# Weights staged in two buffers, low parts in three pieces, and two splits of the last layer moved

## The chip, the cores and the metric

One Trainium2 chip, eight cores, the same program on each; every core computes two of the sixteen graphs. The metric is the device time of the slowest core in microseconds, the median of several executions. TensorE is PE, VectorE is DVE, ScalarE is ACT, GpSimd is POOL in the profile; SP issues all DMAs here.

## What is computed

```python
h = jnp.maximum(_layernorm(x, axis=-1), 0.0)      # x: (16, 512, 384), adj: (16, 512, 512)
x = x + _L0_gnn_ref(h, adj, ...)                  # two layers
h = jnp.maximum(_layernorm(x, axis=-1), 0.0)
x = x + _L1_gnn_ref(h, adj, ...)                  # one layer
...
# a layer of L0
m_left = jnp.einsum('bsh,oh->bso', h, W_left[l])
m_right = jnp.einsum('bsh,oh->bso', h, W_right[l])
u_left = jnp.einsum('bih,bjh->bij', h, m_left) / temper
u_right = jnp.einsum('bih,bjh->bij', h, m_right) / temper
u = u_left * adj_tri + u_left * diag_mask + u_right * jnp.swapaxes(adj_tri, 1, 2)
delta_exp_u = jnp.exp(u) * adj
attention = delta_exp_u / (jnp.sum(delta_exp_u, axis=2, keepdims=True) + 1e-10)
ctx = jnp.matmul(attention, jnp.einsum('bsh,oh->bso', h, W_lin[l]) + b_lin[l])
h = jax.nn.relu(_layer_norm(ctx, ln_a[l], ln_b[l]))
# the layer L1: softmax of h h^T / sqrt(d) times adjacency, normalised, then three
# value matrices (left of, on and right of the diagonal), layer norm, relu
```

## The kernel before

**Precision.** Every operand of a matmul is split into a rounded high part and the rest, its low part, and each product is three matmuls (high x high, high x low, low x high; `mm3`, lines 676 to 678). ScalarE writes the high parts, VectorE or GpSimd the low ones (original minus high part).

**Steps.** A step s stands for one layer of one graph: s = 0 and 1 are L0's first layer for the core's two graphs, 2 and 3 its second layer, 4 and 5 the layer L1. Arrays are 128 partitions by blocks: 4 row blocks (NB) of a graph, 3 feature chunks (NC). For s < 4 a step is: mixed keys `ml` and `mr` (the features times the left and right weight, tile `mix`), scores by row block (`edge_scores_first`, `edge_scores`), VectorE's mask (`mask_of`), ScalarE's exponential (`exp_of`), the product with the adjacency (`weights_of` on GpSimd, `weight_by_dve` on VectorE for three blocks), its split into `d_hi` and `d_lo`, the values `hl`, and context(s), the weighted sum. context(s) is normalised (`edge_rows`, `edge_scale`, `residual`) and the result, `xhat`, is transposed by PE (`transposes(s + 2)`) into the features of step s + 2. PE runs the steps interleaved: context(s - 1) stands among the matmuls of step s, context(2) between `ml` and `mr` of step 3. After step 3's values (`hl`) PE does `edge_scores(3, 2)`, `transposes(4)`, `edge_scores(3, 3)`, `values(4, "hl")` and context(3).

**Order.** Nothing schedules: each engine's block is its instruction list, in the order of the code, and engines meet at semaphores. PE's results go round four PSUM banks (`ring`, in the order of `ring_jobs`); `wait_bank` holds PE until the job four places back has been read out. So `context(3)` needs the low parts of `values(4, "hl")`, which VectorE takes (L1208).

**Weights.** Nine matrices of 384x384, numbered n = 3 * (s // 2) + slot; 6, 7 and 8 are those of L1. Each is loaded (`load_w`, 576 KB) into a staging buffer, rounded by ScalarE into `w_hi` (`split_w`, L449, 128x1152) and subtracted by GpSimd into `w_lo` (`split_w`, L362, 128x1152); both have three slots, so weight n takes the place of n - 3. The first three have a staging buffer each; from n = 3 on all use `w_stage[0]`, and load n waits for the low part of n - 1:

```python
if n >= 3:
    sp.wait_ge(w_lo_done, 1 if n == 3 else n)
```

PE waits for a weight's low part before its first use:

```python
def wait_weight(s, slot):
    pe.wait_ge(w_lo_done, w_number(s, slot) + 1)
```

**Places of the splits.** In step 3 ScalarE rounds weight 6 behind the rows of context(2) (`context_rows`, L544) and the first `mr` tile, and weight 7 behind `shared_norms(2)` (L548); GpSimd subtracts 6 ahead of its part of the normalisation (`scale_and_shift`, L395 and L397) and 7 behind it. Weight 8 follows step 3. At the same place VectorE normalises context(2): a chain of 128x4 instructions (`rsqrt`, L970 to L977; `link` and `steps` make each wait for the one before), interleaved with the low parts of `mr` (L1201), then `residual` (L1065, L1071, L995) with `mask_of(3, 0)` in it, then `pre_scale` with `values_bias`, and `pre_norm(4)` (L1018) writes `xhat`.

**Shared bytes.** The score rows that L1 needs twice (`upper`, L506) lie in `w_stage0`, so ScalarE's first of them waits for all nine low parts. `esum` holds GpSimd's ones.

Of the kernel before, what the change touches and what calls it, by code (L numbers as in the profile page):

```python
# [24 lines left out]
ALU = mybir.AluOpType  # L25
# [81 lines left out]
def gnn_kernel(nc, x_in, adj_in, adjt_in, w_in, vec_in, lnab_in, out):  # L107
    with ExitStack() as ctx:
# [3 lines left out]
        def sem(name):  # L112
# [21 lines left out]
                        for pair in ((mix[:, 0:NB * VW], htb[0][0][:, :]), (mix[:, NB * VW:2 * NB * VW], htb[0][1][:, :])))  # L134
# [15 lines left out]
        w_stage0 = sb("w_stage0", [P, NC, H])  # L150

        w_stage = [w_stage0[:, :, :]] + [r.rearrange("p b s -> p (b s)")[:, 0:NC * H].rearrange("p (c o) -> p c o", c=NC)
                                         for r in (adjt[1][:, :, :], td[:, :, :])]

        upper = [w_stage0[:, :, :].rearrange("p c o -> p (c o)")[:, lo:hi]
                 for lo, hi in ((0, S - P), (S - P, 2 * S - 3 * P))]
        unread = sb("unread", [P, P])
        esum = sb("esum", [P, S])
        pt = sb("pt", [P, 4, H])
# [22 lines left out]
        vec_loaded = [sem(f"vec_loaded{q}") for q in range(2)]  # L182
        w_loaded = [sem(f"w_loaded{q}") for q in range(3)]
        x_loaded = [[sem(f"x_loaded{x}_{b}") for b in range(NB)] for x in range(2)]
# [59 lines left out]
        def bank(name, s, k=0):  # L244
# [3 lines left out]
            return ring[JOBS[name, s, k] % 4]  # L248

        def stage_of(n):  # L250
            return w_stage[n if n < 3 else 0]

# [38 lines left out]
        def _(sp):  # L291
            def load_w(n):
                if n >= 3:

                    sp.wait_ge(w_lo_done, 1 if n == 3 else n)
                sp.dma_start(stage_of(n), w_in[n // 3, n % 3].rearrange("(c p) o -> p c o", p=P)
                             ).then_inc(w_loaded[n if n < 3 else 0], 16)

# [23 lines left out]

            sp.wait_ge(w_lo_done, 2)
            sp.wait_ge(ring_full, job("t", 1, NC - 1))
# [19 lines left out]
        def _(pool):  # L344
            ones = esum[:, 0:P]
            pool.memset(minus_r[:, :].bitcast(F32), -1.0).then_inc(const_done, 1)
# [13 lines left out]
            def split_w(n):  # L360
                pool.wait_ge(w_hi_done, n + 1)
                pool.tensor_tensor(w_lo[:, n % 3, :, :], stage_of(n), w_hi[:, n % 3, :, :].bitcast(F32),  # L362
                                   ALU.subtract).then_inc(w_lo_done, 1)

# [36 lines left out]
            for s in range(4):  # L401
                x = s % 2
                if s > 0:
                    weights_of(s - 1, 2)
                    if s < 3:
                        weights_of(s - 1, 3)
                    weights_lo(s - 1, 2)
                    weights_lo(s - 1, 3)
                if s == 1:
                    split_w(w_number(s + 1, 0))  # L410
                    split_w(w_number(s + 1, 1))
                if s == 3:
                    split_w(w_number(s + 1, 0))
                    for b in SHARED[2]:
                        scale_and_shift(2, b)
                    split_w(w_number(s + 1, 1))
                weights_of(s, 0)
                weights_of(s, 1)
                weights_lo(s, 0)
                weights_lo(s, 1)  # L420
                values_lo(s, "hl", hl_hi[x], hl_lo[x])
                if s == 1:
                    split_w(w_number(s + 1, 2))
            split_w(w_number(4, 2))
            for b in SHARED[3]:
# [16 lines left out]
        def _(act):  # L442
            def split_w(n):
                act.wait_ge(w_loaded[n if n < 3 else 0], 16 if n < 3 else 16 * (n - 1))
                if n >= 3:

                    s = 2 * (n // 3) - 1
                    act.wait_ge(ring_full, job(*[("ml", s, 2), ("mr", s, 2), ("hl", s, 3)][n % 3]))
                act.activation(w_hi[:, n % 3, :, :], stage_of(n), ACT.Copy).then_inc(w_hi_done, 1)  # L449
# [44 lines left out]
            def upper_scores(s, I):  # L494

                if I == 0 and s == 4:

                    act.wait_ge(w_lo_done, 9)
                elif I == 0:

# [3 lines left out]
                else:  # L504
                    act.wait_ge(upper_full, s - 3)
                act.activation(upper[I], score[I][:, (I + 1) * P:S], ACT.Copy).then_inc(upper_copied, 1)  # L506

# [71 lines left out]
            for s in range(4):  # L579
# [7 lines left out]
                if s == 1:  # L587
                    split_w(w_number(s + 1, 0))
                if s == 3:
                    context_rows(2)  # L590
                    mixed_hi_of(s, "mr", range(1))
                    split_w(w_number(s + 1, 0))
                    mixed_hi_of(s, "mr", range(1, NC))
                    shared_norms(2)
                    split_w(w_number(s + 1, 1))
                    exp_of(s, 0)
# [5 lines left out]
                    weight_hi_of(s, 1)  # L602
                    values_hi(s, "hl", hl_hi[x])
                    continue
                mixed_hi_of(s, "mr")
# [68 lines left out]
        def _(pe):  # L674
# [44 lines left out]
            def wait_weight(s, slot):  # L719
                pe.wait_ge(w_lo_done, w_number(s, slot) + 1)  # L720

# [222 lines left out]
        def _(dve):  # L944
# [285 lines left out]
            def mask_of(s, J):  # L1230
# [9 lines left out]
                elif J == 0:  # L1240

                    dve.wait_ge(w_lo_done, 3)
                mark(dve.copy_predicated(right[:, lo:hi], low[:, :].bitcast(I32), left[:, lo:hi]))
# [200 lines left out]
```

## Time and profile before

| | before |
|---|---|
| median of 3 runs | 291.08 us (290.76 to 291.2) |
| the profiled execution | 291.37 us |
| its span on core 0, the slowest | 289.5 us |
| spans of the other cores | 284.9 (core 4) to 289.0 us (core 1) |
| mean granted clock, by core | 0.951 to 0.965 |
| PE busy | 256.6 us, 89% of the span |
| VectorE busy | 181.2 us, 63% |
| ScalarE busy | 115.2 us, 40% |
| GpSimd busy | 108.7 us, 38% |

The span runs from a core's first to its last instruction; the execution's own time is 1.9 us more. "Busy" counts the time in which the engine has an instruction at work; waits are not in it. The granted clock is the share of full speed that PE's clock had. A row of a timeline gives start, duration, engine, line, operation, output <- inputs, shapes, and in brackets how long the engine stood idle before it and what released it.

### The profile page before, as it was taken

The numbers are of one execution on the slowest core, as the hardware profiler recorded it, in microseconds if no ns is written. First come the engines' busy times: TensorE is split into PE (matmuls) and PEld (weight loads), VectorE is DVE, ScalarE is ACT, GpSimd is POOL, SyncE is SP. The second block draws the span as 40 slices with busy tenths as digits, with TensorE's granted clock in tenths as the row PEclk, the third lists the DMA queues.
The fourth block names the chain that finished last, engine by engine and source line by source line (L and its number), as shares of the span: only waits on it lengthen the run. The fifth ranks groups of instructions, "written<-read, shape, count | busy, mean of one in ns | idle before, by whom it ended". The sixth has DMA issues, their size and how long they took to land.

```text
span 289.5 us, 4768 instructions; the slowest of 8 cores (284.9 to 289.5 us)
## 1 busy us (share of the span) xinstructions
PE 256.6 (89%) x1398; PEld 237.4 (82%) x1398; DVE 181.2 (63%) x517; ACT 115.2 (40%) x211; POOL 108.7 (38%) x93
## 2 busy tenths in 40 slices
PE   5489999999999999999998979999999869977900
PEld 5378899889998899998987969999989859967900
DVE  2723564253755334675587978568865893659996
ACT  0453244434375421574334037333467462233220
POOL 2172058533089400295033819503050600233642
PEclk9959999999999999999999989999999997999965
DMA  6994005237101100000003110000000000000023
GB/s 142 304 303 143 0 0 182 57 94 164 44 3 13 69 0 3 0 0 3 0 0 85 37 45 2 1 0 2 0 2 2 0 0 2 0 1 2 13 97 109
DMA packets 8520, 13.93 MB, mean 48 GB/s; under 512 B 688, under 2 KB 6960, under 8 KB 8496
## 3 DMA queue, kind: packets, MB, share of 16 engines
q1 hardware_dynamic: 8496, 13.64, 16.3%
q8 instruction: 12, 0.20, 0.3%
q14 instruction: 12, 0.10, 0.1%
HBM read 12.06 MB, written 1.57 MB: 47 GB/s over the span
## 4 chain that ended last, share of the span: by engine, by line
PE 65%; DVE 16%; issue 9%; DMA 3%; ACT 3%; POOL 2%; DVEq 1%; SPq 1%; ACTq 0%; POOLq 0%
PE ring L676 11%; PE ring L678 11%; PE ring L677 11%; PE score L677 5%; PE score L676 5%; PE score L678 5%; PE ring L732 3%; PE ring L733 3%; PE ring L736 3%; DMA w_stage<-in_w 3%; DVE td L1261 2%; PE ring L825 2%; DVE unread L1262 1%; DVE xres L1071 1%; DVE td L1265 1%
## 5 line engine op out<-in xcount | busy, mean ns | idle before, releaser
L375 POOL TENSOR_TENSOR d_lo<-td,d_hi 128x512 fp32r<-128x512 f32 (+1 forms) x21 | 29.4, 1420 | 41.7 <-ACT d_hi L538 41.7
L381 POOL TENSOR_TENSOR td<-td,adjt 128x512 f32<-128x512 f32 x13 | 17.0, 1320 | 63.7 <-ACT td L487 63.7
L676 PE MATMUL ring<-w_hi,ht_hi 128*128 128x384 f32 x108 | 36.4, 337 | 0.0
L678 PE MATMUL ring<-w_hi,ht_lo 128*128 128x384 f32 x108 | 36.4, 337 | 0.0
L677 PE MATMUL ring<-w_lo,ht_hi 128*128 128x384 f32 x108 | 36.2, 335 | 0.0
L1201 DVE TENSOR_TENSOR mix<-ring,mix 128x512 fp32r<-128x512 f32 x24 | 15.8, 688 | 31.4 <-ACT mix L463 31.4
L676 PE MATMUL score<-ht_hi,mix 128*128 128x256 f32 (+2 forms) x96 | 31.9, 333 | 1.3 <-DVE mix L1201 1.3
L676 PE MATMUL ring<-hl_hi,d_hi 128*128 128x386 f32 x84 | 29.0, 346 | 3.2 <-ACT adjn L560 1.3
L677 PE MATMUL score<-ht_lo,mix 128*128 128x256 f32 (+2 forms) x96 | 31.6, 329 | 0.0
L678 PE MATMUL score<-ht_hi,mix 128*128 128x256 f32 (+2 forms) x96 | 31.4, 327 | 0.0
L362 POOL TENSOR_TENSOR w_lo<-w_stage,w_hi 128x1152 fp32r<-128x1152 f32 x7 | 19.2, 2743 | 31.0 <-ACT w_hi L449 31.0
L678 PE MATMUL ring<-hl_hi,d_lo 128*128 128x386 f32 x84 | 28.7, 342 | 0.0
L677 PE MATMUL ring<-hl_lo,d_hi 128*128 128x386 f32 x84 | 28.7, 341 | 0.0
L538 ACT ACTIVATE d_hi<-td 128x512 fp32r<-128x512 f32 (+1 forms) x24 | 15.7, 667 | 22.8 <-DVE td L1265 14.1
L463 ACT ACTIVATE mix<-ring 128x512 fp32r<-128x512 f32 x24 | 13.5, 599 | 23.7 <-PE ring L678 13.8
L676 PEld LDWEIGHTS score<-ht_hi,mix 128*128 128x128 f32 x96 | 18.5, 192 | 2.9 <-issue 1.6
L678 PEld LDWEIGHTS ring<-w_hi,ht_lo 128*128 128x128 f32 x108 | 20.3, 188 | 0.0
L676 PEld LDWEIGHTS ring<-w_hi,ht_hi 128*128 128x128 f32 x108 | 20.3, 188 | 0.0
L677 PEld LDWEIGHTS ring<-w_lo,ht_hi 128*128 128x128 f32 x108 | 20.3, 188 | 0.0
L676 PEld LDWEIGHTS ring<-hl_hi,d_hi 128*128 128x128 f32 x84 | 16.0, 191 | 4.2 <-issue 4.1
L677 PEld LDWEIGHTS score<-ht_lo,mix 128*128 128x128 f32 x96 | 18.4, 191 | 1.2
L678 PEld LDWEIGHTS score<-ht_hi,mix 128*128 128x128 f32 x96 | 18.3, 191 | 1.2
(169 smaller groups left out, 617.6 us busy)
## 6 DMA issues: line engine op xcount, KB each, us to landing
w_stage<-in_w SPq DMA_DIRECT2D x7, 576.0 KB, 4.2
adjt<-in_adjt SPq DMA_DIRECT2D x2, 1024.0 KB, 8.1
xres<-in_x SPq DMA_DIRECT2D x8, 192.0 KB, 6.5
vec<-in_vec SPq DMA_DIRECT2D x1, 960.0 KB, 7.9
vec<-in_vec SPq DMA_DIRECT2D x1, 768.0 KB, 10.7
out<-xres SPq DMA_DIRECT2D x1, 768.0 KB, 3.5
out<-xres SPq DMA_DIRECT2D x4, 192.0 KB, 2.1
adjt<-in_w SPq DMA_DIRECT2D x1, 576.0 KB, 9.4
```

The costliest lines, as they stand in the source:

```text
L362: pool.tensor_tensor(w_lo[:, n % 3, :, :], stage_of(n), w_hi[:, n % 3, :, :].bitcast(F32), ALU.subtract).then_inc(w_lo_done, 1)
L375: pool.tensor_tensor(d_lo[:, J, 0:w], td[:, J, 0:w], d_hi[:, J, 0:w].bitcast(F32), ALU.subtract).then_inc(weight_lo, 1)
L381: pool.tensor_tensor(td[:, J, 0:S], td[:, J, 0:S], adjt[s % 2][:, J, :], ALU.mult).then_inc(weight_done, 1)
L463: act.activation(hi[:, k, :], bank(name, s, k)[:, :], ACT.Copy).then_inc(mixed_hi, 1)
L538: act.activation(d_hi[:, J, 0:w], td[:, J, 0:w], ACT.Copy).then_inc(weight_hi, 1)
L676: pe.matmul(dst, a[0], b[0], start=start, stop=False)
L677: pe.matmul(dst, a[0], b[1], start=False, stop=False)
L678: return pe.matmul(dst, a[1], b[0], start=False, stop=stop)
L732: pe.matmul(bank(name, s, c)[:, :], w[0], high, start=k == 0, stop=False)
L733: pe.matmul(bank(name, s, c)[:, :], w[1], high, start=False, stop=False)
L736: m = pe.matmul(bank(name, s, c)[:, :], weight(slot, k, c * P, (c + 1) * P)[0], feat(s, k, 0, S)[1], start=False, stop=k == NC - 1)
L1201: dve.tensor_tensor(lo[:, k, :], bank(name, s, k)[:, :], hi[:, k, :].bitcast(F32), ALU.subtract).then_inc(mixed_lo, 1)
```

## The change

- A second staging buffer, `w_stage1`: from weight 3 on, odd ones go to `w_stage[0]`, even ones to `w_stage[3]`; load n (n > 4) waits for the low part of n - 2, load 4 for none.
- GpSimd's subtraction of a weight becomes three of 128x384, one for each chunk; all counts of `w_lo_done` are multiplied by three, and PE still waits for all three pieces.
- Weight 6: ScalarE rounds it ahead of `context_rows(2)`. GpSimd's order is unchanged there.
- Weight 7: ScalarE rounds it behind `values_hi(3, "hl")`, ahead of `exp_of(3, 2)`; GpSimd subtracts it behind `values_lo(3, "hl")`, right ahead of weight 8.
- `upper` and the ones get buffers of their own; ScalarE's wait for all low parts goes.

```diff
--- before.py
+++ after.py
@@ -149,13 +149,13 @@
         td = sb("td", [P, NB, DW])
         w_stage0 = sb("w_stage0", [P, NC, H])
 
+        w_stage1 = sb("w_stage1", [P, NC, H])
         w_stage = [w_stage0[:, :, :]] + [r.rearrange("p b s -> p (b s)")[:, 0:NC * H].rearrange("p (c o) -> p c o", c=NC)
-                                         for r in (adjt[1][:, :, :], td[:, :, :])]
-
-        upper = [w_stage0[:, :, :].rearrange("p c o -> p (c o)")[:, lo:hi]
-                 for lo, hi in ((0, S - P), (S - P, 2 * S - 3 * P))]
+                                         for r in (adjt[1][:, :, :], td[:, :, :])] + [w_stage1[:, :, :]]
+
+        upper = [sb(f"upper{I}", [P, S - (I + 1) * P]) for I in range(2)]
         unread = sb("unread", [P, P])
-        esum = sb("esum", [P, S])
+        all_ones = sb("all_ones", [P, P])
         pt = sb("pt", [P, 4, H])
 
         bias_rows = sb("bias_rows", [P, 3, H], F32R)
@@ -180,7 +180,7 @@
 
         const_done = sem("const_done")
         vec_loaded = [sem(f"vec_loaded{q}") for q in range(2)]
-        w_loaded = [sem(f"w_loaded{q}") for q in range(3)]
+        w_loaded = [sem(f"w_loaded{q}") for q in range(4)]
         x_loaded = [[sem(f"x_loaded{x}_{b}") for b in range(NB)] for x in range(2)]
         adj_loaded = [sem(f"adj_loaded{x}") for x in range(2)]
         w_hi_done = sem("w_hi_done")
@@ -247,8 +247,15 @@
                 return score[k]
             return ring[JOBS[name, s, k] % 4]
 
+        def stage_number(n):
+            return n if n < 3 else 3 * (1 - n % 2)
+
         def stage_of(n):
-            return w_stage[n if n < 3 else 0]
+            return w_stage[stage_number(n)]
+
+        def stage_loads(n):
+
+            return 16 * (1 if n < 3 else (n + 1) // 2 if n % 2 else n // 2 - 1)
 
         def w_number(s, slot):
             return 3 * (s // 2) + slot
@@ -290,11 +297,12 @@
         @block.sync
         def _(sp):
             def load_w(n):
-                if n >= 3:
-
-                    sp.wait_ge(w_lo_done, 1 if n == 3 else n)
+                if n == 3:
+                    sp.wait_ge(w_lo_done, NC)
+                elif n > 4:
+                    sp.wait_ge(w_lo_done, NC * (n - 1))
                 sp.dma_start(stage_of(n), w_in[n // 3, n % 3].rearrange("(c p) o -> p c o", p=P)
-                             ).then_inc(w_loaded[n if n < 3 else 0], 16)
+                             ).then_inc(w_loaded[stage_number(n)], 16)
 
             def load_adj(x):
                 sp.dma_start(adjt[x][:, :, :], adjt_in[x].rearrange("(b p) s -> p b s", p=P)).then_inc(adj_loaded[x], 16)
@@ -320,7 +328,7 @@
             sp.dma_start(lnab[:, :, :], lnab_in).then_inc(vec_loaded[0], 16)
             load_w(3)
 
-            sp.wait_ge(w_lo_done, 2)
+            sp.wait_ge(w_lo_done, NC * 2)
             sp.wait_ge(ring_full, job("t", 1, NC - 1))
             load_adj(1)
             load_w(4)
@@ -342,7 +350,7 @@
 
         @block.gpsimd
         def _(pool):
-            ones = esum[:, 0:P]
+            ones = all_ones[:, :]
             pool.memset(minus_r[:, :].bitcast(F32), -1.0).then_inc(const_done, 1)
             pool.memset(ones, 1.0).then_inc(pool_chain, 1)
             pool.memset(ident[:, :], 0.0).then_inc(pool_chain, 1)
@@ -359,8 +367,9 @@
 
             def split_w(n):
                 pool.wait_ge(w_hi_done, n + 1)
-                pool.tensor_tensor(w_lo[:, n % 3, :, :], stage_of(n), w_hi[:, n % 3, :, :].bitcast(F32),
-                                   ALU.subtract).then_inc(w_lo_done, 1)
+                for k in range(NC):
+                    pool.tensor_tensor(w_lo[:, n % 3, k, :], stage_of(n)[:, k, :], w_hi[:, n % 3, k, :].bitcast(F32),
+                                       ALU.subtract).then_inc(w_lo_done, 1)
 
             def values_lo(s, name, hi, lo, ks=range(NB)):
                 for k in ks:
@@ -413,7 +422,6 @@
                     split_w(w_number(s + 1, 0))
                     for b in SHARED[2]:
                         scale_and_shift(2, b)
-                    split_w(w_number(s + 1, 1))
                 weights_of(s, 0)
                 weights_of(s, 1)
                 weights_lo(s, 0)
@@ -421,6 +429,7 @@
                 values_lo(s, "hl", hl_hi[x], hl_lo[x])
                 if s == 1:
                     split_w(w_number(s + 1, 2))
+            split_w(w_number(4, 1))
             split_w(w_number(4, 2))
             for b in SHARED[3]:
                 scale_and_shift(3, b)
@@ -441,7 +450,7 @@
         @block.scalar
         def _(act):
             def split_w(n):
-                act.wait_ge(w_loaded[n if n < 3 else 0], 16 if n < 3 else 16 * (n - 1))
+                act.wait_ge(w_loaded[stage_number(n)], stage_loads(n))
                 if n >= 3:
 
                     s = 2 * (n // 3) - 1
@@ -493,17 +502,14 @@
 
             def upper_scores(s, I):
 
-                if I == 0 and s == 4:
-
-                    act.wait_ge(w_lo_done, 9)
-                elif I == 0:
+                if I == 0 and s == 5:
 
                     act.wait_ge(score_full, count(4, NB - 1))
                 if I == 0:
                     act.wait_ge(score_full, count(s, 0))
                 else:
                     act.wait_ge(upper_full, s - 3)
-                act.activation(upper[I], score[I][:, (I + 1) * P:S], ACT.Copy).then_inc(upper_copied, 1)
+                act.activation(upper[I][:, :], score[I][:, (I + 1) * P:S], ACT.Copy).then_inc(upper_copied, 1)
 
             def max_diag(s):
 
@@ -587,12 +593,10 @@
                 if s == 1:
                     split_w(w_number(s + 1, 0))
                 if s == 3:
+                    split_w(w_number(s + 1, 0))
                     context_rows(2)
-                    mixed_hi_of(s, "mr", range(1))
-                    split_w(w_number(s + 1, 0))
-                    mixed_hi_of(s, "mr", range(1, NC))
+                    mixed_hi_of(s, "mr")
                     shared_norms(2)
-                    split_w(w_number(s + 1, 1))
                     exp_of(s, 0)
                     pre_norm(4, xhat)
                     exp_of(s, 1)
@@ -601,6 +605,7 @@
                     weight_hi_of(s, 0)
                     weight_hi_of(s, 1)
                     values_hi(s, "hl", hl_hi[x])
+                    split_w(w_number(s + 1, 1))
                     continue
                 mixed_hi_of(s, "mr")
                 if s == 1:
@@ -717,7 +722,7 @@
                 pe.wait_ge(ht_lo_done, count(s, k, NC))
 
             def wait_weight(s, slot):
-                pe.wait_ge(w_lo_done, w_number(s, slot) + 1)
+                pe.wait_ge(w_lo_done, NC * (w_number(s, slot) + 1))
 
             def mix_keys(s, name, slot):
                 wait_weight(s, slot)
@@ -1239,7 +1244,7 @@
                     dve.wait_ge(*weight_split(s - 1, J))
                 elif J == 0:
 
-                    dve.wait_ge(w_lo_done, 3)
+                    dve.wait_ge(w_lo_done, NC * 3)
                 mark(dve.copy_predicated(right[:, lo:hi], low[:, :].bitcast(I32), left[:, lo:hi]))
                 if J > 0:
                     dve.scalar_tensor_tensor(t[:, 0:lo], left[:, 0:lo], ROOT_H, adjt[x][:, J, 0:lo], ALU.mult, ALU.mult)
```

On ScalarE, the part from the fourth step's mixed keys (`mix`, three `ml` tiles) to the split of weight 8. Rows of `w_hi` are the splits, `xhat<-ring` the rows of context(2), `td<-td` the exponentials. Before:

```order
37 L463 ACTIVATE mix<-ring 128x512 x3
38 L544 ACTIVATE xhat<-ring,small 128x384 x4
39 L463 ACTIVATE mix<-ring 128x512
40 L449 ACTIVATE w_hi<-w_stage 128x1152
41 L463 ACTIVATE mix<-ring 128x512 x2
42 L548 ACTIVATE xhat<-xhat,small 128x384 x2
43 L449 ACTIVATE w_hi<-w_stage 128x1152
```

and now:

```order
37 L472 ACTIVATE mix<-ring 128x512 x3
38 L458 ACTIVATE w_hi<-w_stage 128x1152
39 L550 ACTIVATE xhat<-ring,small 128x384 x4
40 L472 ACTIVATE mix<-ring 128x512 x3
41 L554 ACTIVATE xhat<-xhat,small 128x384 x2
```

Weight 6 has gone ahead of the context's four rows and weight 7 out of this part. Further down, now:

```order
45 L465 ACTIVATE ht_hi<-ring 128x512 x3
46 L544 ACTIVATE d_hi<-td 128x512 x2
47 L479 ACTIVATE hl_hi<-pt 128x384 x4
48 L458 ACTIVATE w_hi<-w_stage 128x1152
49 L496 ACTIVATE td<-td 128x512 x2
50 L544 ACTIVATE d_hi<-td 128x512 x2
51 L458 ACTIVATE w_hi<-w_stage 128x1152
```

Weight 7 is the row between the values (`hl_hi`) and the two exponentials; before, the exponentials came right behind the values.

On GpSimd, the same stretch, from the low parts of context(2)'s weights on. Before:

```order
35 L375 TENSOR_TENSOR d_lo<-td,d_hi 128x512 x2
36 L362 TENSOR_TENSOR w_lo<-w_stage,w_hi 128x1152
37 L395 TENSOR_TENSOR xhat<-xhat,vec 128x384
38 L397 TENSOR_TENSOR xhat<-xhat,vec 128x384
39 L395 TENSOR_TENSOR xhat<-xhat,vec 128x384
40 L397 TENSOR_TENSOR xhat<-xhat,vec 128x384
41 L362 TENSOR_TENSOR w_lo<-w_stage,w_hi 128x1152
42 L381 TENSOR_TENSOR td<-td,adjt 128x512 x2
43 L375 TENSOR_TENSOR d_lo<-td,d_hi 128x512 x2
44 L369 TENSOR_TENSOR hl_lo<-pt,hl_hi 128x384 x4
45 L362 TENSOR_TENSOR w_lo<-w_stage,w_hi 128x1152
```

and now:

```order
36 L371 TENSOR_TENSOR w_lo<-w_stage,w_hi 128x384 x3
37 L404 TENSOR_TENSOR xhat<-xhat,vec 128x384
38 L406 TENSOR_TENSOR xhat<-xhat,vec 128x384
39 L404 TENSOR_TENSOR xhat<-xhat,vec 128x384
40 L406 TENSOR_TENSOR xhat<-xhat,vec 128x384
41 L390 TENSOR_TENSOR td<-td,adjt 128x512 x2
42 L384 TENSOR_TENSOR d_lo<-td,d_hi 128x512 x2
43 L378 TENSOR_TENSOR hl_lo<-pt,hl_hi 128x384 x4
44 L371 TENSOR_TENSOR w_lo<-w_stage,w_hi 128x384 x6
```

The piece of 128x1152 between the normalisation and the weights (`td`) is gone; six pieces of 128x384 stand behind the four values.

## Rows read from the trace of the kernel before

**Rows 1.** Stretches of core 0: PE, PEld, DVE, ACT, POOL busy, PEclk, DMA, GB/s.

```profile
170.00:175.00 5.00, 4.91 (x21) 4.27 (x22) 4.15 (x11) 3.67 (x9) 1.95 (x2) 0.66 0.00 0
...
180.00:200.00 20.00, 20.00 (x120) 19.62 (x119) 12.95 (x41) 7.01 (x13) 5.33 (x4) 1.00 0.00 1
```

**Rows 2.** Waits of PE on core 0: total us, times, longest.

```profile
PE ring L825 <- DVE xhat L1018: 1.9, 1, 1.9
...
PE score L676 <- DVE mix L1201: 1.3, 1, 1.3
```

**Rows 3.** PE's timeline, core 0: start us, us, engine, line, operation.

```profile
157.84 0.47 PE L676 MATMUL score<-ht_hi,mix 128*128 128x512 f32 x1 [1.33 <-DVE mix L1201]
...
170.09 1.99 PE L825 MATMUL ring<-ident,xhat 128*128 128x128 f32 x12 [1.90 <-DVE xhat L1018]
...
176.21 0.34 PE L750 MATMUL ring<-bias_rows,minus_r 128*128 128x384 f32 x1
...
183.24 0.34 PE L676 MATMUL ring<-hl_hi,d_hi 128*128 128x386 f32 x1
```

**Rows 4.** VectorE's timeline, core 0, same columns.

```profile
149.81 2.53 DVE L972 TENSOR_TENSOR small<-small 128x4 f32<-128x4 f32 x1
...
152.91 0.69 DVE L1201 TENSOR_TENSOR mix<-ring,mix 128x512 fp32r<-128x512 f32 x1
...
156.54 0.55 DVE L1071 SCALAR_TENSOR_TENSOR xres<-xhat,xres 128x384 f32<-128x384 f32 x1
157.01 0.68 DVE L1201 TENSOR_TENSOR mix<-ring,mix 128x512 fp32r<-128x512 f32 x1
...
161.95 2.63 DVE L1071 SCALAR_TENSOR_TENSOR xres<-xhat,xres 128x384 f32<-128x384 f32 x1
```

**Rows 5.** GpSimd's timeline, core 0.

```profile
13.72 2.62 POOL L362 TENSOR_TENSOR w_lo<-w_stage,w_hi 128x1152 fp32r<-128x1152 f32 x1 [10.78 <-ACT w_hi L449]
...
85.83 3.66 POOL L369 TENSOR_TENSOR hl_lo<-pt,hl_hi 128x384 fp32r<-128x384 f32 x4
...
149.63 2.69 POOL L362 TENSOR_TENSOR w_lo<-w_stage,w_hi 128x1152 fp32r<-128x1152 f32 x1 [11.99 <-ACT w_hi L449]
...
161.47 2.69 POOL L362 TENSOR_TENSOR w_lo<-w_stage,w_hi 128x1152 fp32r<-128x1152 f32 x1
```

**Rows 6.** VectorE again, core 0, the third layer's normalisation.

```profile
206.91 0.16 DVE L972 TENSOR_TENSOR small<-small 128x4 f32<-128x4 f32 x1
```

**Rows 7.** ScalarE's timeline, core 0.

```profile
139.88 0.58 ACT L544 ACTIVATE xhat<-ring,small 128x384 f32<-128x384 f32 x1 [1.54 <-DVE small L1038]
...
148.33 1.16 ACT L449 ACTIVATE w_hi<-w_stage 128x1152 fp32r<-128x1152 f32 x1
149.93 0.60 ACT L463 ACTIVATE mix<-ring 128x512 fp32r<-128x512 f32 x1 [0.44 <-PE ring L678]
```

**Rows 8.** PE's first matmul with a weight, core 0.

```profile
16.59 0.77 PE L732 MATMUL ring<-ht_hi,w_hi 128*128 128x512 f32 x1 [0.77 <-ACT ht_hi L456]
```

**Rows 9.** PE's timeline, core 1.

```profile
170.09 1.55 PE L825 MATMUL ring<-ident,xhat 128*128 128x128 f32 x12 [1.87 <-DVE xhat L1018]
...
175.15 0.41 PE L750 MATMUL ring<-bias_rows,minus_r 128*128 128x384 f32 x1
...
183.11 0.41 PE L676 MATMUL ring<-hl_hi,d_hi 128*128 128x386 f32 x1 [0.69 <-DVE hl_lo L1208]
```

**Rows 10.** ScalarE's timeline, core 1.

```profile
172.11 1.55 ACT L456 ACTIVATE ht_hi<-ring 128x512 fp32r<-128x512 f32 x3
...
176.24 1.15 ACT L487 ACTIVATE td<-td 128x512 f32<-128x512 f32 x2
```

**Rows 11.** VectorE's timeline, core 1.

```profile
176.98 2.70 DVE L1269 TENSOR_TENSOR td<-td,adjt 128x512 f32<-128x512 f32 x2 [0.58 <-ACT td L487]
...
182.31 1.94 DVE L1208 TENSOR_TENSOR hl_lo<-ring,hl_hi 128x384 fp32r<-128x384 f32 x4
```

**Rows 12.** GpSimd's timeline, core 1.

```profile
176.84 5.00 POOL L369 TENSOR_TENSOR hl_lo<-pt,hl_hi 128x384 fp32r<-128x384 f32 x4
```

## The prediction, made before the changed kernel had run

> **What bounds the kernel now.** I read the stretches first. In nearly all of them from 20 to 220 us TensorE is busy from end to end, and the clock is full; the one that stands out is 170 to 175 us, where the granted clock is 0.66 on average [rows 1]. After it, from 180 us on, PE is full again [rows 1]. So a gain has to come from places where PE stands still, or from the tail. Second view, PE's own waits: before 200 us and after the start there are two on core 0, 1.33 us for a low part of the mixed keys (`mix`) and 1.90 us for the normalised rows (`xhat`), both released by VectorE [rows 2, 3]. Third view, VectorE's timeline ahead of them. Two of its instructions are far too long: a 128x4 product takes 2.53 us at 149.81 and a 128x384 residual addition takes 2.63 us at 161.95 [rows 4]. The same instructions take 0.16 us and 0.55 us elsewhere [rows 4, 6]. The fourth view, GpSimd's timeline, gives the cause: `w_lo<-w_stage,w_hi`, 128x1152, runs from 149.63 to 152.32 and from 161.47 to 164.16, and each long VectorE instruction ends within about 0.4 us of it [rows 5]. VectorE instructions with two SBUF inputs stand until the GpSimd one is through. These are the low parts of weights 6 and 7, both of which the change moves.
>
> **Weight 6, first stall.** Its split moves on ScalarE to right behind the mixed keys `ml`, and on GpSimd it follows by itself, since GpSimd was idle for 11.99 us waiting for that rounding [rows 5]. ScalarE sat idle for 1.54 us ahead of the rows of context(2) at 139.88 [rows 7]; the rounding takes 1.16 us [rows 7], so it fits there: cost zero, and if the cover were gone, at most 1.16 us on rows that PE doesn't wait for at this point. The stall falls: 2.53 - 0.16 = 2.4 us. But the next low part needs ScalarE's copy of the second `mr` tile, ready at 149.93 + 0.60 = 150.53 [rows 7]. It goes from 152.91 to about 150.6, a shift of 2.3 us [rows 4]. The third low part goes from 157.01 to 154.7, ready at 155.4. PE came to this point at 157.84 - 1.33 = 156.51 [rows 3], so the whole wait of 1.33 us goes, with about 1 us to spare.
>
> **Weight 7, second stall.** The residual addition falls from 2.63 to 0.55 us: 2.1 us more on VectorE's chain, 4.4 us with the first. The rows that PE waited for until 170.09 [rows 3] are then ready at about 165.7. PE comes there at 170.09 - 1.90 - 1.33 = 166.86, so this wait goes too, and PE is ahead by 3.2 us. Without the gap I expect no low clock behind it. What the low clock costs is read from two cores: on core 0 the transposes start at 170.09 and the first matmul of values(4, "hl") at 176.21 [rows 3], on core 1, which had the same wait of 1.87 us but no low clock, at 170.09 and 175.15 [rows 9]: 1.06 us.
>
> **What is late next.** PE starts context(3) at 183.24 on core 0 [rows 3]. On core 1, with the faster PE, it starts at 183.11 all the same, after a wait of 0.69 us for VectorE's `hl_lo` [rows 9]. So the start of context(3) is already set by VectorE, and the 1.06 us of clock are worth only 0.13. I follow that chain from core 1. PE would come at 166.86 + (183.11 - 0.69 - 170.09) = 179.2. VectorE's chain: the transposes start at 166.86 and give their first tile 1.2 to 1.55 us later (1.55 for all twelve [rows 9]), so ScalarE's `ht_hi`, at 172.11 [rows 10] where an exponential had kept it busy, starts at about 168.2: 3.9 us earlier. From there ScalarE works without a break to the exponentials of row blocks 2 and 3 at 176.24 [rows 10]. **Here the moved split 7 stands in front of them**: +1.1 us (1.16 alone, the next one starts about 0.1 before an end). The exponential starts at 176.24 - 3.9 + 1.1 = 173.4, 2.8 us earlier. Behind it are queued VectorE's two weight products and two low parts, from 176.98 to `hl_lo` at 182.31 [rows 11], and PE's context(3) waits for these. They contend with GpSimd's values already [rows 12]: the four products of GpSimd take 5.00 us there and 3.66 us where VectorE leaves them alone [rows 5]. With split 7 now right behind, GpSimd stays busy through the four VectorE instructions as before, so I leave their 5.33 us as they are. Context(3) starts at 183.11 - 2.8 = 180.3, that is 2.9 us earlier on core 0, after a PE wait of 1.1 us. Bounds: had VectorE's chain no hold, PE's 179.2 would give 4.0; with the whole 1.16 and the later end of the transposes (1.55), it is 2.6. I take 2.9, since the chain from 172.11 on is read row by row.
>
> **The three pieces.** Four 128x384 products take 3.66 us, 0.915 each; three make 2.75 against 2.69 for one of 128x1152 [rows 5]: +0.06 for each of nine. At the start, weight 0's low part would end at 13.72 + 2.75 = 16.47 instead of 16.34 [rows 5]; PE's first weight matmul starts at 16.59, released by ScalarE [rows 8]. Cost 0, at most 0.1. If a two-input VectorE instruction still meets a piece, it waits for at most 0.9 us instead of 2.7.
>
> **Loads and buffers.** The fifth load no longer waits for a split on SP's queue and goes right behind the second adjacency; vectors behind it land later by one 576 KB load and are used only at the end of graph 2. The buffers of their own take a wait from ScalarE's first `upper` copy, which was released by PE anyway. Both cost and give nothing.
>
> **Sum.** PE's own part is 1.33 + 1.90 of waits and the low clock, 4.0 us at context(3) (183.24 to 179.2); 1.1 of it comes back as the wait there: -2.9 us. From there every engine hangs on PE or on what follows context(3), and nothing is tied to an absolute time, so it stays -2.9 at the end. The profiled execution took 291.37 us with a span of 289.5; the median is 291.08, 0.3 below it. 291.08 - 2.9 = **288.2 us**.
>
> **The rivals.**
> A: nothing holds context(3), and the gain is 4.0: 287.0 us. For it: GpSimd's values may finish earlier and leave VectorE alone for its last low parts. Against: split 7 and split 8 follow at once. 0.08.
> B: half clock in context(3). The 1.1 us gap lies in front of it; a 1.33 us gap was followed by full clock on core 0, one of 1.90 us by low clock, one of 1.87 us on core 1 by none. A mean of 0.66 over 5 us is 3.4 us at half clock, 1.2 GHz, and the rest at 2.4 [rows 1]; dense matmuls lose half of that, 1.7: 289.9 us. It decides for the kernel's time if it falls on the slowest core. 0.12.
> C: the change doesn't do what it says: the two long instructions are not held by the split, and come back as long. Only their coincidence twice speaks for me; 291.1 us. 0.06.
> D, slower: GpSimd keeps the port from one piece to the next. Ten GpSimd products (four values, six pieces) now stand in a row beside VectorE's four; if two of them pass in front of each VectorE instruction, not one, each waits 0.91 us more, 3.6 in all. Context(3) then starts at 183.9, 0.7 later than now, behind a PE gap of 4.7 us, with half clock after it (1.7): 291.8 to 293.5, say 293. It decides from 0.75 us per instruction. Against: beside four GpSimd products the four VectorE ones pass in 5.3 us, one by one [rows 11, 12]. 0.06. The Trainium skill ("SBUF — State Buffer", section "SBUF: two separate sides") calls the port pair that VectorE and GpSimd share an exclusive lock: it goes to whichever instruction starts first, for the whole instruction, and blocks the other fully. Taken at its hardest, with each GpSimd product first in line, that rule gives this rival's time or a later one; the trace shows full blocking, as it says (2.53 us for 128x4), but turns being taken.
>
> **The numbers.** Forecast 0.68. The measurement of this kernel tells 0.2% (0.6 us) from no change. Faster by more: forecast, A and B, 0.88; within it: C, 0.06; slower: D, 0.06. Range 286.7 to 290.2: from A to B, each with 0.3 for the scatter between runs; outside are C and D and little else.
>
> **What would show it.** Right: GpSimd's first w_lo piece of weight 6 at about 139.5; no VectorE instruction over 1.5 us in the normalisation after context(2); PE without a wait from 20 us to context(3), transposes(4) at about 166.9 and full clock after; then one wait of about 1 us on `hl_lo` at 180. Wrong: a PE wait of 2 us or more ahead of context(3), a low clock within it, or low parts of weight 6 that lengthen `ml` work. If the first two steps are seen and the total moves by less than 2 us, my error is behind context(3).

## The result, and the profile after

The changed kernel takes 287.94 us (median of 4, 287.86 to 288.78) against 291.14 us for the one before, measured again beside it: ratio 0.9899, interval 0.9879 to 0.992. Run once more in a later comparison it took 287.77 us against 291.44, ratio 0.9882, interval 0.9855 to 0.9908.

| | before | after |
|---|---|---|
| median | 291.14 us | 287.94 us |
| profiled execution | 291.37 us | 288.78 us |
| its span on the slowest core | 289.5 us (core 0) | 287.2 us (core 1) |
| PE busy | 256.6 us | 255.0 us |
| GpSimd busy | 108.7 us | 110.9 us |
| the stretch M, median of 8 cores | 43.85 us | 40.46 us |
| from context(3) to the end, by core | 104.8 to 106.5 us | 105.6 to 107.2 us |

**M** is a ruler that I use from here on: from VectorE's first reading of context(2) (the first `small<-ring`, at 139.36 on core 0 before, 139.62 on core 1 after) to PE's first matmul of context(3) (183.24 and 180.07). It agrees between the eight cores of a kernel within 0.03 us in most kernels (0.06 in two, 0.22 and 0.24 in e0 and before the change), while the moment at which it begins varies by 1.6 to 3.4 us between cores, and the time behind it by 0.1 to 2.7 us. The edits below, except e10's, act inside M, so M resolves what the median can't. But it measures this stretch alone: in the table below a median moved by up to 1.2 us more or less than its M.

The rows of VectorE after, core 1, that answer to [rows 4], and the start of the low parts:

```profile
139.62 0.16 DVE L1042 TENSOR_SCALAR small<-ring 128x1 f32<-128x1 f32 x1
...
150.06 0.16 DVE L977 TENSOR_TENSOR small<-small 128x4 f32<-128x4 f32 x1
...
150.88 0.69 DVE L1206 TENSOR_TENSOR mix<-ring,mix 128x512 fp32r<-128x512 f32 x1
...
159.94 0.55 DVE L1076 SCALAR_TENSOR_TENSOR xres<-xhat,xres 128x384 f32<-128x384 f32 x1
...
165.34 1.25 DVE L1023 TENSOR_SCALAR xhat<-xres,moments,small 128x384 f32<-128x384 f32 x3
...
174.02 2.64 DVE L1274 TENSOR_TENSOR td<-td,adjt 128x512 f32<-128x512 f32 x2 [1.51 <-ACT td L496]
...
177.86 1.49 DVE L1279 TENSOR_TENSOR d_lo<-td,d_hi 128x512 fp32r<-128x512 f32 x1
179.28 1.94 DVE L1213 TENSOR_TENSOR hl_lo<-ring,hl_hi 128x384 fp32r<-128x384 f32 x4
```

Both stalls are gone: 0.16 us for 2.53, 0.55 for 2.63. Between the first row and the residual's end no VectorE instruction takes over 1.3 us. Further down VectorE now waits 1.51 us for ScalarE's exponential, where it waited 0.58 [rows 11]. ScalarE's rows show why, with weight 6 in its gap and weight 7 in front of the exponentials:

```profile
138.47 1.18 ACT L458 ACTIVATE w_hi<-w_stage 128x1152 fp32r<-128x1152 f32 x1
140.14 0.58 ACT L550 ACTIVATE xhat<-ring,small 128x384 f32<-128x384 f32 x1 [0.49 <-DVE small L1043]
...
168.09 1.58 ACT L465 ACTIVATE ht_hi<-ring 128x512 fp32r<-128x512 f32 x3
...
172.24 1.17 ACT L458 ACTIVATE w_hi<-w_stage 128x1152 fp32r<-128x1152 f32 x1
173.29 1.15 ACT L496 ACTIVATE td<-td 128x512 f32<-128x512 f32 x2
```

GpSimd after, core 1. The three pieces of a weight stand merged in one row:

```profile
13.66 2.90 POOL L371 TENSOR_TENSOR w_lo<-w_stage,w_hi 128x384 fp32r<-128x384 f32 x3 [10.74 <-ACT w_hi L458]
...
139.79 2.96 POOL L371 TENSOR_TENSOR w_lo<-w_stage,w_hi 128x384 fp32r<-128x384 f32 x3 [1.90 <-ACT w_hi L458]
...
172.82 4.57 POOL L378 TENSOR_TENSOR hl_lo<-pt,hl_hi 128x384 fp32r<-128x384 f32 x4
177.35 6.75 POOL L371 TENSOR_TENSOR w_lo<-w_stage,w_hi 128x384 fp32r<-128x384 f32 x6
```

And PE's timeline after, core 1:

```profile
16.82 0.77 PE L737 MATMUL ring<-ht_hi,w_hi 128*128 128x512 f32 x1 [1.07 <-POOL w_lo L371]
...
154.16 0.40 PE L681 MATMUL score<-ht_hi,mix 128*128 128x512 f32 x1
154.39 0.40 PE L682 MATMUL score<-ht_lo,mix 128*128 128x512 f32 x1
...
166.74 1.47 PE L830 MATMUL ring<-ident,xhat 128*128 128x128 f32 x12
...
171.22 0.34 PE L755 MATMUL ring<-bias_rows,minus_r 128*128 128x384 f32 x1
...
180.07 0.42 PE L681 MATMUL ring<-hl_hi,d_hi 128*128 128x386 f32 x1 [1.72 <-DVE hl_lo L1213]
```

The two waits of [rows 2, 3] are gone; the transposes start without a mark. What is left between 20 and 200 us is one wait for `hl_lo` ahead of context(3), on all eight cores, 1.63 to 1.72 us. The clock stays full on both sides of it (1.00 from 165 to 200 us on every core). Core 1 by stretches; the columns are the stretch and its length, the busy time of PE, PE's weight loads, VectorE, ScalarE and GpSimd with their instructions, the granted clock, DMA's share and GB/s:

```profile
165.00:180.00 15.00, 13.36 (x84) 12.63 (x82) 12.50 (x26) 11.44 (x21) 10.97 (x9) 1.00 0.00 1
180.00:200.00 20.00, 19.93 (x118) 19.57 (x119) 12.92 (x41) 5.66 (x11) 6.70 (x7) 1.00 0.00 1
225.00:240.00 15.00, 11.61 (x52) 9.91 (x51) 10.26 (x26) 6.74 (x17) 2.56 (x2) 0.89 0.00 1
```

### The profile page after: what moved, and what is told of

The parts are those of the page before. It is cut to its first block, busy times and chain, and to the rows that moved or that the text cites. A ratio compares the mean times of both kernels' runs of the same rounds, so it can differ in the third digit from the quotient of the medians.

```text
span 287.2 us, 4784 instructions; the slowest of 8 cores (283.7 to 287.2 us)
## 1 busy us (share of the span) xinstructions
PE 255.0 (89%) x1398; PEld 236.1 (82%) x1398; DVE 178.9 (62%) x517; ACT 114.9 (40%) x211; POOL 110.9 (39%) x111
## 4 chain that ended last, share of the span: by engine, by line
PE 69%; DVE 12%; issue 9%; ACT 4%; DMA 3%; POOL 1%; DVEq 1%; SPq 1%; ACTq 0%; POOLq 0%
PE ring L681 12%; PE ring L683 12%; PE ring L682 12%; PE score L682 6%; PE score L681 6%; PE score L683 6%; PE ring L737 3%; PE ring L738 3%; PE ring L741 3%; DMA w_stage<-in_w 3%; PE ring L830 2%; DVE td L1266 2%; DVE unread L1267 1%; DVE td L1270 1%; POOL w_lo L371 1%
## 5 line engine op out<-in xcount | busy, mean ns | idle before, releaser
L681 PE MATMUL score<-ht_hi,mix 128*128 128x256 f32 (+2 forms) x96 | 31.4, 327 | 0.0
L683 PE MATMUL score<-ht_hi,mix 128*128 128x256 f32 (+2 forms) x96 | 30.9, 322 | 0.0
L371 POOL TENSOR_TENSOR w_lo<-w_stage,w_hi 128x384 fp32r<-128x384 f32 x21 | 21.6, 1059 | 18.5 <-ACT w_hi L458 18.5
L550 ACT ACTIVATE xhat<-ring,small 128x384 f32<-128x384 f32 x16 | 9.3, 582 | 25.3 <-DVE small L1043 25.3
L681 PEld LDWEIGHTS score<-ht_hi,mix 128*128 128x128 f32 x96 | 18.0, 188 | 1.2
```

Source lines behind the costliest of these rows:

```text
L371: pool.tensor_tensor(w_lo[:, n % 3, k, :], stage_of(n)[:, k, :], w_hi[:, n % 3, k, :].bitcast(F32), ALU.subtract).then_inc(w_lo_done, 1)
L550: act.activation(rows_of[q][:, b, :], bank("c", q, b)[:, 0:H], ACT.Copy, scale=rden[:, b:b + 1]).then_inc(context_read, 1)
L681: pe.matmul(dst, a[0], b[0], start=start, stop=False)
L683: return pe.matmul(dst, a[1], b[0], start=False, stop=stop)
```

## The experiments

Twelve runs followed, in three comparisons of four, each comparison beside the kernel before; one of the twelve is the change again. M (median of the eight cores) and PE's wait ahead of context(3) come from the profile.

| kernel | median, before beside it | ratio, interval | M | PE waits |
|---|---|---|---|---|
| before | | | 43.85 | 0 to 0.76 |
| e0 buffers alone | 291.53, 291.44 | 1.0013, 0.9993 to 1.0033 | 43.92 | 0 |
| the change | 287.94, 291.14 | 0.9899, 0.9879 to 0.992 | 40.46 | 1.7 |
| the change again | 287.77, 291.44 | 0.9882, 0.9855 to 0.9908 | 40.46 | 1.7 |
| e1 both moved, one piece | 290.27, 290.96 | 0.9972, 0.995 to 0.9994 | 42.08 | 3.3 |
| e2 pieces, old places | 288.24, 290.96 | 0.9919, 0.9887 to 0.9951 | 41.96 | 0.7 |
| e3 weight 6 moved, one piece | 287.52, 290.96 | 0.9903, 0.9869 to 0.9938 | 41.47 | 0.7 |
| e4 weight 7 moved, one piece | 292.06, 290.96 | 1.0043, 1.0024 to 1.0062 | 44.28 | 3.3 |
| e9 weight 6 moved, pieces | 288.75, 291.18 | 0.9913, 0.9887 to 0.994 | 40.76 | 0.7 |
| e5 weight 7 rounded late | 287.01, 291.18 | 0.9856, 0.9833 to 0.9879 | 40.19 | 1.4 |
| e6 pieces held back | 287.43, 291.18 | 0.9869, 0.9841 to 0.9897 | 40.12 | 1.3 |
| e7 both of these | 286.41, 291.18 | 0.9834, 0.9808 to 0.9861 | 39.49 | 0.7 |
| e10 first three in one piece | 287.59, 291.44 | 0.9873, 0.9847 to 0.9899 | 40.46 | 1.7 |
| e11 e7 and e10 | 285.88, 291.44 | 0.9814, 0.9777 to 0.985 | 39.49 | 0.7 |

**The buffers alone.** Against the change: both splits back at their old places, one instruction each.

```diff
-                for k in range(NC):
-                    pool.tensor_tensor(w_lo[:, n % 3, k, :], stage_of(n)[:, k, :], ...)
+                pool.tensor_tensor(w_lo[:, n % 3, :, :], stage_of(n), ...)
```

> The buffers alone: a second staging buffer and own tiles for upper and the ones, both splits at their places of before, one instruction each. Theory (loads and buffers cost and give nothing): 291.1 us. Rival (the earlier load or the dropped wait is part of the gain): under 290.5.

291.53 us and M of 43.92: loads, staging buffers and the wait dropped from `upper` give nothing that shows.

**Moves without pieces, pieces without moves.** e1 has the edit just shown and keeps the moves.

> Both splits moved as in the change, but each weight's low part in one instruction of 128x1152 again. Theory (the pieces matter only where a split now stands beside VectorE's last two-input instructions): the two waits of PE go as in the change, but weight 7's subtraction now runs from about 177.5 to 180.2 us beside the low part d_lo of row block 3, which then ends at about 181 instead of 179.4; context(3) starts at about 181.7 instead of 180.1, behind a PE wait of over 3 us, and the clock may fall after it (up to 1.7 more). 289.5 to 291.2 us. Rival (the moves do it all, pieces are worth nothing): 288 us, or 0.2 less by a cheaper first split.

290.27 us, within the theory's range; the rival's 288 is out. VectorE of e1, core 0, shows the price, which the expectation put at 1.6 us (181 instead of 179.4):

```profile
177.15 1.32 DVE L1278 TENSOR_TENSOR d_lo<-td,d_hi 128x512 fp32r<-128x512 f32 x1
178.40 3.12 DVE L1278 TENSOR_TENSOR d_lo<-td,d_hi 128x512 fp32r<-128x512 f32 x1
```

3.12 us where the change has 1.49: 1.63 us, and M is 1.62 longer (42.08 against 40.46). PE waited 3.25 us or more there, and behind it the clock fell: 0.91 over 180 to 200 us on core 0, to 0.85 on core 6. That is what I had priced as rival B; behind the change's own gap of 1.7 us it did not come.

e2 keeps pieces and buffers and puts the splits back. ScalarE's part (weight 7's line behind `values_hi` and GpSimd's move are left out here):

```diff
                 if s == 3:
+                    context_rows(2)
+                    mixed_hi_of(s, "mr", range(1))
                     split_w(w_number(s + 1, 0))
-                    context_rows(2)
-                    mixed_hi_of(s, "mr")
+                    mixed_hi_of(s, "mr", range(1, NC))
                     shared_norms(2)
+                    split_w(w_number(s + 1, 1))
```

> Three pieces and two buffers, but both splits at their places of before. Theory: the 128x4 product waits for one piece, at most 1 us, instead of 2.5; some of the small two-input instructions behind it meet the second and third piece, so that of 2.3 us about 1 to 1.7 is won; the residual addition beside weight 7 wins about 1.5. No rounding of weight 7 stands in front of the exponentials of row blocks 2 and 3, so context(3) comes 2 to 3 us earlier than before: 288.2 to 289.2 us. Rival (the places count, not the pieces): 291 us.

288.24 us; M is 1.89 shorter, just under the expected "2 to 3". VectorE of e2, core 4:

```profile
149.76 0.86 DVE L978 TENSOR_TENSOR small<-small 128x4 f32<-128x4 f32 x1
151.09 0.50 DVE L979 SCALAR_TENSOR_TENSOR small<-small 128x4 f32<-128x4 f32 x1 [0.47 <-DVE small L978]
...
152.12 0.45 DVE L980 SCALAR_TENSOR_TENSOR small<-small 128x4 f32<-128x4 f32 x1
```

One wait of 2.53 us has become three of 0.70, 0.34 and 0.29 beyond the plain 0.16: a chain of small instructions meets piece after piece. Only the cutting differs here from the kernel before at this place, and the stall follows it: so it was GpSimd's instruction that held VectorE, and not ScalarE's rounding or a load.

**One weight at a time.** e3 and e4 move one weight each, in one piece.

> Weight 6 alone moved, in one instruction, weight 7 at its place of before. Theory: the first stall goes (2.3 us on VectorE), the second stays (residual addition 2.6 us). PE's first wait goes, the second shrinks to about 0.9; context(3) 2.3 us earlier, since nothing new stands in front of the exponentials: 288.7 us. Rival (PE's waits set the end): only 1.33 us, 289.8.

> Weight 7 alone moved, in one instruction, weight 6 at its place of before. Theory: the residual addition takes 0.55 us and PE's second wait goes, but ScalarE's rounding (1.1 us) ahead of the exponentials and the whole subtraction beside d_lo (about 1.8 us) take more back than the 2.1 us: context(3) 0.5 to 1 us later than before, 291.5 to 292 us, or more with a low clock. Rival (weight 7's move is a gain by itself): 289.0 us.

e3: M 2.38 us shorter (2.3 expected); the second stall stands (2.62 us at 159.53 on core 6). The median, 287.52 us, is 1.2 below my 288.7, and its ratio, 0.9903, is that of the whole change (0.9899), although M is 1.01 longer. So the median can't tell the change from weight 6's move alone; what is said of weight 7 rests on M. e4: slower, 292.06, M 0.43 longer (0.5 to 1 expected). The two together, -2.38 + 0.43 = -1.95, are nearly e1's -1.77. So in one piece weight 7's move is a loss: it frees 2.1 us on VectorE's chain and pays ScalarE's rounding and the blocked `d_lo`.

e9 asks the same of weight 7 in pieces. It is the change with weight 7 at its old place, on ScalarE as shown and on GpSimd likewise:

```diff
                     shared_norms(2)
+                    split_w(w_number(s + 1, 1))
                     exp_of(s, 0)
 ...
                     values_hi(s, "hl", hl_hi[x])
-                    split_w(w_number(s + 1, 1))
```

> The change with weight 7 put back to its place of before, in pieces. Theory: the residual addition meets one piece and takes 1.2 to 1.3 us instead of 2.6 (0.55 in the change), which PE doesn't see, as it comes to the transposes at 166.9 anyway; and no rounding stands in front of the exponentials: context(3) at about 179.1, 286.9 us, a us better than the change. Rival (weight 7's move is worth its place): 288 us or more.

This missed: 288.75 us, and M 0.3 longer than the change, not 1 shorter. The residual addition took 0.95 us, less than I gave it, but that was not all. VectorE of e9, core 7:

```profile
160.13 0.95 DVE L1076 SCALAR_TENSOR_TENSOR xres<-xhat,xres 128x384 f32<-128x384 f32 x1
...
162.47 0.50 DVE L1012 TENSOR_SCALAR small<-moments 128x4 f32<-128x4 f32 x1
...
163.35 0.87 DVE L975 TENSOR_SCALAR small<-small 128x4 int32<-128x4 int32 x1
...
166.81 1.25 DVE L1023 TENSOR_SCALAR xhat<-xres,moments,small 128x384 f32<-128x384 f32 x3
```

From the residual to `xhat` it is 6.68 us, 5.40 in the change: small instructions with one input are held too, the first beside the last piece (which ends at 162.94), the second beside GpSimd's 128x512 product that follows it (162.91 to 164.20). PE waits 0.5 us at the transposes. So the rival holds, the median at its 288 or more: weight 7's place in the change is worth 0.3 us of M. The medians of the two (ratios 0.9913 and 0.9899) are not told apart.

**Where the rest of the hold lies.** The change leaves PE waiting 1.7 us ahead of context(3). e5 takes ScalarE's rounding of weight 7 out of the way:

```diff
                     values_hi(s, "hl", hl_hi[x])
-                    split_w(w_number(s + 1, 1))
                     continue
 ...
             weight_hi_of(3, 3)
+            split_w(w_number(4, 1))
             split_w(w_number(4, 2))
             values_hi(4, "hl", hl_hi[0])
```

> The change, but ScalarE rounds weight 7 next to weight 8, behind the high parts of row blocks 2 and 3, so that nothing new stands in front of their exponentials. Theory (ScalarE's rounding holds the chain to context(3) by its 1.1 us): the exponentials start at about 172.2 instead of 173.3, context(3) at about 179.0 instead of 180.1, PE's wait falls from 1.7 to about 0.6: 286.9 us. Rival (GpSimd's low parts of the values hold it, and VectorE's four instructions just wait longer for the port): as the change, 287.9.

The median came out as the theory had it, 287.01, but M says that this was not its doing: 0.27 us shorter instead of 1.1. The exponentials did come 1.05 us earlier, but the two roundings in a row now delayed ScalarE's `hl_hi`. VectorE of e5, core 7:

```profile
176.49 1.36 DVE L1279 TENSOR_TENSOR d_lo<-td,d_hi 128x512 fp32r<-128x512 f32 x1
178.46 2.15 DVE L1213 TENSOR_TENSOR hl_lo<-ring,hl_hi 128x384 fp32r<-128x384 f32 x4 [0.61 <-ACT hl_hi L482]
```

And ScalarE of the same core, both roundings merged in the first row:

```profile
175.77 2.21 ACT L458 ACTIVATE w_hi<-w_stage 128x1152 fp32r<-128x1152 f32 x2
177.88 1.62 ACT L482 ACTIVATE hl_hi<-ring 128x384 fp32r<-128x384 f32 x4
```

e6 holds GpSimd's pieces instead:

```diff
+            pool.wait_ge(weight_lo_dve, 2)
             split_w(w_number(4, 1))
             split_w(w_number(4, 2))
```

> The change, but GpSimd takes the low parts of weights 7 and 8 only when VectorE's low parts of row blocks 2 and 3 are done. Theory (the pieces still cost VectorE the port): the last d_lo falls from 1.49 to about 0.7 us, context(3) 0.7 us earlier: 287.2. Rival (with pieces the port costs nothing more): 287.9.

287.43 us; M 0.34 shorter, half of the 0.7. VectorE of e6, core 7:

```profile
177.71 0.68 DVE L1280 TENSOR_TENSOR d_lo<-td,d_hi 128x512 fp32r<-128x512 f32 x1
178.77 2.14 DVE L1214 TENSOR_TENSOR hl_lo<-ring,hl_hi 128x384 fp32r<-128x384 f32 x4 [0.39 <-ACT hl_hi L483]
```

The last `d_lo` takes 0.68 us, as expected, but `hl_lo` then waits 0.39 us for ScalarE, where weight 8's rounding stands in front. Two holds lie behind one another, and each edit alone runs into the other.

e7 does both and moves weight 8's rounding behind `values_hi(4, "hl")`.

> Both: weight 7 rounded behind the high parts of row blocks 2 and 3, weight 8 behind the values of step 4, and GpSimd's pieces of both held until VectorE's d_lo are done. Theory: the exponentials come 1.1 us earlier; but GpSimd's four values, from 172.8 us on, then cover all of VectorE's four instructions, so the second gain is small: context(3) at 178.6 to 179.0, 286.5 to 286.9 us. Rival: as e5 plus e6 in full, 1.8 us better than the change, 286.1.

286.41 us, ratio 0.9834; M 0.97 shorter than the change and PE's wait down to 0.7 us. That is nearly the theory (1.1 to 1.5 us), and the rival's full 1.8 is out by M. The median fell by more than M, 1.5 us (1.9 by the ratios); from context(3) to the end the profiled execution took 105.1 us on all eight cores, where that of the change took 105.6 to 107.2. No run shows that this part is the edit's doing.

**The start.** e10 gives the first three weights one instruction that counts as three.

> The change with the low parts of the first three weights in one instruction each. In the profile of the change three pieces take 2.90 us at the start against 2.62 for one, and PE's first matmul waits for them on seven of eight cores. Theory: 0.15 to 0.3 us less than the change, 287.6 to 287.8. Rival (the start is hidden as I had forecast): no difference.

287.59 us, 0.18 below the change beside it; the intervals overlap almost wholly, so what the start costs at the end remains unresolved.

> The first three in one instruction, weight 7 rounded behind the high parts of row blocks 2 and 3, weight 8 behind the values of step 4, GpSimd's pieces of both held until VectorE's low parts are done. Theory: as e7 less 0.2 us, 286.2 us, ratio 0.983. Rival: e7's lead over the change was luck of the clock, then 287.2 or more.

285.88 us, ratio 0.9814 against 0.9882 for the change on the same chip; the intervals lie just apart (up to 0.985, from 0.9855). M is e7's 39.49. It has the lowest median of all, ahead of the kernel before and of the change.

> The change itself, beside the three below on one chip: 287.9 us, ratio 0.99.

It came out so; M is the same to 0.01 us.

## Why the prediction was right, and where its terms were off

**The bound and the two stalls: shown.** The signs came: GpSimd's first piece of weight 6 at 139.79, the transposes at 166.74, then one wait, for `hl_lo`. 2.4 us of the first stall fell (2.53 to 0.16); the next low part comes 2.29 us earlier on the ruler, 2.3 forecast. The second fell by 2.08. `xhat` comes 4.28 us earlier (30.00 to 25.72 from the start of M), 4.4 forecast. Both PE waits and the low clock at 170 us are gone. e0 excludes buffers and loads, e2 shows GpSimd's instruction as what held VectorE, e3 puts 2.38 us of M to weight 6.

**What is late next: shown, the term mis-sized.** Context(3) waits for `hl_lo`, as forecast, with ScalarE's rounding in front of the exponentials. I gave 2.9 us; M fell by 3.39. The missing 0.5 is mostly PE's arrival. I took a wait at its printed length. But rows of PE overlap: 0.40 us long, 0.23 apart (154.16 and 154.39 above), and a wait is counted from the end of the last row, so that each costs some 0.17 us more than its mark. For two waits that is 0.34; PE reached the transposes 27.12 us after the start of M, I had 27.50. That its wait ahead of context(3) is 1.7 and not 1.1 us has a second reason: I had read 12.33 us from the transposes to PE's arrival there on core 1 before, and it took 11.61 (166.74 to 180.07 - 1.72). Of the 0.72 us, 0.58 lie between the transposes and the first matmul of `values(4, "hl")`: 5.06 us then [rows 9], 4.48 now (166.74 to 171.22).

**ScalarE's 1.1 us: right as a shift, wrong as a price.** The exponentials came 3.17 us earlier, 2.8 forecast, with ScalarE's rounding (1.17 us at 172.24) in front. But taking it away alone gave 0.27 (e5), since ScalarE's next work is held by the same roundings. Only with the roundings and the pieces both out of the way came 0.97 back (e7).

**The pieces: the price was off.** I gave 0.06 us for each split; three pieces take 2.90 us against 2.62 at the start, +0.28. I had called the start free with PE's first matmul released by ScalarE; after the change GpSimd releases it on all eight cores, on three of eight before, and it starts 3.16 us after GpSimd's first subtraction (16.82 - 13.66), where it was 2.87 [rows 5, 8]. So "at most 0.1" was too little there by 0.2 us; what of it reaches the end is not resolved (e10). What pieces are worth I had only named as "at most 0.9 us instead of 2.7": between e1 and the change it is 1.62 us of M, half of the whole gain.

**The rivals.** A (4.0 us) did not come: the hold was there. B did not come in the change; a gap of 3.3 us brought its low clock on fifteen of sixteen cores (e1 and e4). C is excluded by e2. D did not come: VectorE's four instructions took 5.26 us (174.02 to 179.28), as the 5.33 before. But only the last two of the four met pieces (GpSimd's values end at 177.35), and the second of these took 1.49 us, 1.35 before the change and 0.68 without GpSimd beside it (e6). In e1 the same `d_lo` took 3.12 us, so some 2.4 us of GpSimd's instruction of 1152 elements passed in front of it. With that the lock rule of the Trainium skill ("SBUF — State Buffer", section "SBUF: two separate sides") agrees. In the change, with work queued on both engines, neither was shut out: the two took turns, in the 5.26 us just given.

**The end.** M gave 3.39 us, the median 3.20, with an interval of 2.3 to 3.5, so the two agree; that the median came within 0.3 us of the forecast while M was 0.5 off is chance inside that interval. The profiled executions show what scatters: there the slowest core's span fell by only 2.3 us (289.5 to 287.2), M by 3.42 of it, while the time ahead of M was 0.26 longer and that behind it 0.89. In the profiled execution of the change five cores took 107.1 us or so from context(3) on, three 105.6. The five, core 1 among them, have a granted clock of 0.89 in the stretch from 225 to 240 us (row above); the three, core 0 among them, have 1.00. Counted from context(3), core 1 arrives about 1.5 us later than core 0 at the next wait. All 0.89 means here is some 3.3 us at 1.2 GHz instead of 2.4, an estimate from the row, in a stretch in which PE had just stood for 1.33 us, as it had on core 0. I had no term for it. What decides which core gets it was not tried.

## What to carry to other kernels

An engine off the critical path can set the end by holding one that is on it: look for an instruction that takes many times what its twin takes elsewhere, and for what ran on GpSimd in just that time. Moving such work into a gap paid in full (weight 6); moving it next to other two-input instructions paid only in pieces (weight 7, by M: +0.43 us whole with weight 6 unmoved, +0.61 with it moved, -0.30 in pieces). When the median scatters by more than the edit is worth, measure from one event to another on every core, and say beside it what the median did; and when a stall goes, look for two holds behind one another before pricing the next one.

## What the runs showed of the hardware that I had not expected

- GpSimd's two-input instructions also held one-input VectorE instructions from SBUF to SBUF: 128x4 `TENSOR_SCALAR` rows took 0.50 us (beside a piece) and 0.87 us (beside a 128x512 product) in e9, and ended within 0.03 us of GpSimd's instruction; before the change the same rows took 0.17 and 0.16. `BATCH_NORM_STATS2` beside the pieces kept its 0.55.
- Three GpSimd products of 128x384 took 2.90 to 2.98 us where little or nothing ran beside them, one of 128x1152 2.62 to 2.69.
- PE gaps and the clock behind them: 1.13 to 1.22 us (e2, e3) and 1.7 us (the change) were followed by full clock on all eight cores; 1.86 to 1.91 us by the low clock on five of eight cores before the change and on all eight in e0; 3.3 us by a lower one, 0.85 to 0.94 in e1 over 180 to 200 us, 0.91 on seven cores of e4 and full on the eighth.
